# A state space layer: an eighth state buffer, with step size rows in Y's buffer and one buffer for B's values

## What was changed

`hb` gets an eighth buffer. The first three states of a group now use buffers 0 to 2 in even groups and 3 to 5 in odd ones, the kept ones 6 and 7. A scan of a third state waits for the transpose of six transposes before, no longer for that of three before. The reduction that keeps the last column of three states now reads them in their own order, so that `carry_of` loses its permutation; the wait that guards it moves from the third scan of a group to the first scan of the group after. To make room, `dte` (dt's rows on their way to HBM) becomes a part of `ysb`, Y's buffer in SBUF, and `Bt`, B's values, has one buffer instead of two. `ln_small` therefore waits until GpSimd has read `ysb` and until BD of the stretch before is built, and the copy of Y waits until the step size rows are stored.

```diff
--- before.py
+++ after.py
@@ -129,9 +129,8 @@
         st = sb("st", [128, 8], F32)
         st1 = sb("st1", [128, NW * NTB, 4], F32)
         dtp = sb("dtp", [128, T], BF16)
-        dte = sb("dte", [128, 128], BF16)
         Ct = [sb("Ct_a", [128, NTB, NT], BF16), sb("Ct_b", [128, NTB, NT], BF16)]
-        Bt = [sb("Bt_a", [128, NS, NTB, 2], BF16), sb("Bt_b", [128, NS, NTB, 2], BF16)]
+        Bt = sb("Bt", [128, NS, NTB, 2], BF16)
         diagm = sb("diagm", [128, 128], mybir.dt.int16)
         BD = sb("BD", [128, NS, NTB, 128], BF16)
         CD = sb("CD", [128, NT, NTB, 128], BF16)
@@ -148,11 +147,12 @@
         sz = [sb("sz_a", [128, T], BF16), sb("sz_b", [128, T], BF16)]
 
         dA = [sb("dA_" + c, [128, T], F32) for c in "abcd"]
-        hb = sb("hb", [128, 7, T], BF16)
+        hb = sb("hb", [128, 8, T], BF16)
         hT = [sb("hT_" + c, [128, NTB, 128], BF16) for c in "abcd"]
         carry = sb("carry", [128, NJ * NS], F32)
         ysb = sb("ysb", [128, T], F32)
         Cev = ysb[0:4, 0:64].bitcast(BF16)
+        dte = ysb[:, 64:128].bitcast(BF16)
         Cev0 = ysb[0:4, 512:1024].bitcast(BF16)
 
         ygt = sb("ygt", [128, NJ, 128], BF16)
@@ -213,14 +213,12 @@
 
             odd = g // 4 % 2
             if kept(g % NS):
-                return 5 + odd
-            return (3, 4, 2)[g % 4] if odd else g % 4
+                return 6 + odd
+            return 3 * odd + g % 4
 
         def carry_of(g):
 
             j, n = g // NS % NJ, g % NS
-            if n % 4 < 3 and g // 4 % 2 == 1:
-                return j * NS + n // 4 * 4 + (1, 2, 0)[n % 4]
             return j * NS + n
 
         NOQ = (NW - 1) * NJ
@@ -494,7 +492,7 @@
                     if n == 13 and ts is not None:
                         sync.wait_ge(aSM, ts - NTB + 1)
                         sync.dma_start(out=h_C_of(ts), in_=Cev).then_inc(qCS, 16)
-                        sync.dma_start(out=h_dt[ts // NTB][:, tok(ts % NTB)], in_=dte[:]).then_inc(qDS, 16)
+                        sync.dma_start(out=h_dt[ts // NTB][:, tok(ts % NTB)], in_=dte).then_inc(qDS, 16)
 
             sync.wait_ge(pX, NG)
             for u in (6, 7):
@@ -918,16 +916,18 @@
                 scalar.activation(out=st1[:, i, 3:4], in_=st[:, 4:5], func=AF.Exp, bias=cns[:, 3:4])
                 scalar.activation(out=st1[:, i, 0:1], in_=st[:, 4:5], func=AF.Exp, scale=-0.5).then_inc(aRS, 1)
 
-            def ln_small(i):
+            def ln_small(i, s):
                 wb = (i // NTB) % 2
                 scalar.wait_ge(pLN, i - NTB + 1)
+                scalar.wait_ge(gYG, s)
                 if i > NTB:
                     scalar.wait_ge(qDS, 16 * (i - NTB))
-                scalar.copy(out=dte[:], in_=M1[:, 0:128])
+                scalar.copy(out=dte, in_=M1[:, 0:128])
                 scalar.wait_ge(qCS, c_stored(i - 1))
                 scalar.copy(out=Cev, in_=M1[0:4, 160:288])
                 scalar.copy(out=Ct[wb][:, i % NTB, :], in_=M1[:, 128:140])
-                scalar.copy(out=Bt[wb][:, :, i % NTB, :], in_=M1[:, 140:156].unsqueeze(2).to_broadcast([128, NS, 2])).then_inc(aSM, 1)
+                scalar.wait_ge(vBD, 4 * (i // NTB))
+                scalar.copy(out=Bt[:, :, i % NTB, :], in_=M1[:, 140:156].unsqueeze(2).to_broadcast([128, NS, 2])).then_inc(aSM, 1)
 
             def rstd_two(P):
 
@@ -961,7 +961,7 @@
                 if P < 2:
                     scalar.copy(out=Cev0[:, two(P)], in_=pYt[0:4, 512:768])
                 scalar.copy(out=Ct[0][:, pair, :], in_=both[:, :, 0:12])
-                scalar.copy(out=Bt[0][:, :, pair, :].rearrange("p n t r -> p t n r"),
+                scalar.copy(out=Bt[:, :, pair, :].rearrange("p n t r -> p t n r"),
                             in_=both[:, :, 12:28].unsqueeze(3).to_broadcast([128, 2, NS, 2])).then_inc(aSP, 1)
 
             def take_x(p, h):
@@ -1072,6 +1072,7 @@
                             scalar.wait_ge(qCS, 16)
                         if lnsmall_step(s - 1) is not None:
                             scalar.wait_ge(qCS, c_stored(lnsmall_step(s - 1)))
+                            scalar.wait_ge(qDS, 16 * (lnsmall_step(s - 1) - NTB + 1))
                         if s >= 2:
                             scalar.wait_ge(gYG, s - 1)
                         scalar.copy(out=ysb[:], in_=pYt[:]).then_inc(aYS, 1)
@@ -1104,7 +1105,7 @@
                         nst += 1
                         last_T = t1
                     if n == 13 and ts is not None:
-                        ln_small(ts)
+                        ln_small(ts, s)
                     if n == 14 and t2 is not None:
                         scalar.wait_ge(gT2, t2 + 1)
                         rstd(st2[:, 5:6], st2[:, 3:4], st2[:, 4:5], st1[:, t2, 3:4], aR2, t2)
@@ -1181,7 +1182,7 @@
                 vector.wait_ge(aSP, P + 1)
                 vector.tensor_tensor(out=BD[:, :, pair, :].bitcast(mybir.dt.int32),
                                      in0=diagm[:].bitcast(mybir.dt.int32).unsqueeze(1).unsqueeze(1).to_broadcast([128, NS, 2, 64]),
-                                     in1=Bt[0][:, :, pair, :].bitcast(mybir.dt.int32).to_broadcast([128, NS, 2, 64]),
+                                     in1=Bt[:, :, pair, :].bitcast(mybir.dt.int32).to_broadcast([128, NS, 2, 64]),
                                      op=ALU.bitwise_and).then_inc(vBD, 1)
 
             vector.wait_ge(qID, 16)
@@ -1222,7 +1223,7 @@
                 four = slice(4 * b, 4 * b + 4)
                 vector.tensor_tensor(out=BD[:, four, :, :].rearrange("p n t c -> p (n t) c").bitcast(mybir.dt.int32),
                                      in0=mask.unsqueeze(1).to_broadcast([128, 4 * NTB, 64]),
-                                     in1=Bt[w % 2][:, four, :, :].rearrange("p n t c -> p (n t) c").bitcast(mybir.dt.int32).to_broadcast([128, 4 * NTB, 64]),
+                                     in1=Bt[:, four, :, :].rearrange("p n t c -> p (n t) c").bitcast(mybir.dt.int32).to_broadcast([128, 4 * NTB, 64]),
                                      op=ALU.bitwise_and).then_inc(vBD, 1)
 
             def scan(g):
@@ -1233,11 +1234,11 @@
                 tc = t_count(g)
                 if kept(n) and g >= 8:
                     vector.wait_ge(pYK, g // 4 - 1)
-                before = tc - (3 if n % 4 == 2 else 6)
+                before = tc - 6
                 if not kept(n) and before >= 0:
                     vector.wait_ge(qH[before % NH], 16 * (before // NH + 1))
-                if n % 4 == 2 and g >= 4:
-                    vector.wait_ge(vK, tiny + min(g // 4, NB - 4 * NJ))
+                if n % 4 == 0 and g >= 8:
+                    vector.wait_ge(vK, tiny + min(g // 4 - 1, NB - 4 * NJ))
                 if w >= 1 and kept(n):
                     vector.wait_ge(gKC, (g - NJ * NS) // 4 + 1)
                 first = 0.0 if w == 0 else carry[:, carry_of(g):carry_of(g) + 1]
@@ -1248,7 +1249,7 @@
 
                 vector.wait_ge(vS, g0 + 3)
                 c0 = g0 // NS % NJ * NS + g0 % NS
-                b0 = min(hb_of(g0), 2)
+                b0 = hb_of(g0)
                 vector.tensor_reduce(out=carry[:, c0:c0 + 3], in_=hb[:, b0:b0 + 3, T - 1:T],
                                      axis=mybir.AxisListType.X, op=ALU.max).then_inc(vK, 1)
```

## The computation

```python
xn = layernorm(x)
# the selective scan layer, on xn
proj = einsum('bld,od->blo', xn, W_in)
x_s, z, B_s, C_s, dt = split(proj, ...)
x_s = silu(causal_conv4(x_s, conv_w) + conv_b)
dt = softplus(dt @ W_dt.T + b_dt)
A = -exp(A_log)
# for each token t, channel d, state n:
#   h = exp(dt*A) * h + dt * B_s * x_s
#   y = sum over n of h * C_s
y = (y + x_s * D) * silu(z)
attn = layernorm(xn + y @ W_out.T) * ln_g + ln_b
# the dense part, on xn too
ffn = (xn @ CB.T) * (SCB / 127) + bias
return x + attn + ffn
```

## The kernel as it stood

| quantity | value |
|---|---|
| time, median of 3 runs | 2571.24 us (2556.48 to 2577.63) |
| the profiled execution | 2567.14 us |
| its span (slowest core, core 7) | 2565.6 us |
| spans of cores 0 to 7 | 2546.1, 2555.7, 2548.6, 2560.7, 2543.7, 2536.2, 2556.6, 2565.6 us |
| VectorE busy (core 7) | 2426.4 us, 95% |
| TensorE matmul busy | 2148.2 us, 84% |
| ScalarE busy | 2031.4 us, 79% |
| GpSimd busy | 1640.6 us, 64% |
| mean granted TensorE clock, by core | 0.952 to 0.962 |

### One profiled run, no edit

How to read it: one execution, slowest core, us unless ns; L and a number is a source line. 1 busy time by engine, 2 the same in 40 slices (tenths; PEclk the granted TensorE clock), 3 DMA queues, 4 the chain that set the end, 5 groups by cost and what they waited for, 6 DMA issues and landing times.

```text
span 2565.6 us, 61439 instructions; the slowest of 8 cores (2536.2 to 2565.6 us)
## 1 busy us (share of the span) xinstructions
PE 2148.2 (84%) x20096; PEld 1408.7 (55%) x20096; DVE 2426.4 (95%) x1349; ACT 2031.4 (79%) x2395; POOL 1640.6 (64%) x1471
## 2 busy tenths in 40 slices
PE   6777878777888898898788898888788898889888
PEld 4555555555555555555455565555555555555553
DVE  7999999899999999999999999999999999999967
ACT  6788888777788878888688888878867888888822
POOL 3655565446766766766886666767696666665663
PEclk9899999898899999999999999999999999999989
DMA  7999999988999999999999999999988999998794
GB/s 149 140 172 172 182 183 173 147 154 174 196 187 192 211 187 200 192 198 203 186 208 186 195 186 190 205 189 204 201 166 174 198 186 192 188 184 181 153 229 137
DMA packets 1106317, 471.32 MB, mean 184 GB/s; under 512 B 1031380, under 2 KB 1037780, under 8 KB 1106008
## 3 DMA queue, kind: packets, MB, share of 16 engines
q1 hardware_dynamic: 1082536, 412.07, 85.8%
q0 software_dynamic: 22752, 55.13, 10.8%
q10 hardware_dynamic: 720, 0.19, 0.0%
HBM read 207.48 MB, written 57.18 MB: 103 GB/s over the span
## 4 chain that ended last, share of the span: by engine, by line
PE 25%; DVE 20%; issue 18%; DMA 15%; ACT 10%; POOL 8%; SPq 3%; DVEq 1%; ACTq 0%; POOLq 0%
DVE hb L1244 19%; PE pM_t L652 8%; PE pM_t L787 3%; DMA hT_a<-hb 3%; PE pY_t L635 3%; PE pX_b L613 3%; DMA hT_d<-hb 3%; ACT dA_c L1039 3%; SPq L377 2%; POOL hb L1366 2%; DMA hT_b<-hb 2%; PE pX_a L613 2%; DMA xres<-x 2%; ACT dA_d L1039 2%; PE pM_t L684 1%
## 5 line engine op out<-in xcount | busy, mean ns | idle before, releaser
L1366 POOL TENSOR_TENSOR hb<-hb,Cbc 128x1024 bf16<-128x1024 bf16 x256 | 544.0, 2125 | 152.9 <-DVE hb L1244 123.8
L1244 DVE TENSOR_TENSOR_SCAN hb<-dA_c,carry,pX_a 128x1024 bf16<-128x1024 f32 x192 | 447.8, 2332 | 42.7 <-DMA hT_c<-hb 18.9
L1244 DVE TENSOR_TENSOR_SCAN hb<-dA_b,carry,pX_b 128x1024 bf16<-128x1024 f32 x192 | 447.7, 2332 | 4.8 <-PE pX_b L613 3.0
L1244 DVE TENSOR_TENSOR_SCAN hb<-dA_a,carry,pX_a 128x1024 bf16<-128x1024 f32 x192 | 445.7, 2321 | 4.3 <-PE pX_a L613 2.5
L1244 DVE TENSOR_TENSOR_SCAN hb<-dA_d,carry,pX_b 128x1024 bf16<-128x1024 f32 x192 | 445.8, 2322 | 2.0 <-PE pX_a L613 0.8
L652 PE MATMUL pM_t<-xnT,wx 128*128 128x512 bf16 x1024 | 281.8, 412 | 14.6 <-DMA xnT<-h_xnT 7.4
L652 PE MATMUL pM_t<-xnT,wz 128*128 128x512 bf16 x1024 | 265.7, 394 | 1.2 <-ACT ff L1061 0.8
L613 PE MATMUL pX_b<-BD,dtuT_a 128*128 128x128 bf16 x2048 | 164.5, 226 | 85.9 <-DVE hb L1244 83.8
L613 PE MATMUL pX_b<-BD,dtuT_b 128*128 128x128 bf16 x2048 | 168.9, 229 | 72.9 <-DVE hb L1244 70.5
L613 PE MATMUL pX_a<-BD,dtuT_b 128*128 128x128 bf16 x2048 | 161.8, 224 | 65.0 <-DVE hb L1244 54.6
L613 PE MATMUL pX_a<-BD,dtuT_a 128*128 128x128 bf16 x2048 | 159.4, 222 | 67.3 <-DVE hb L1244 59.0
(11 more groups left out here) (343 smaller groups left out, 5361.9 us busy)
## 6 DMA issues: line engine op xcount, KB each, us to landing
wo_a<-h_WoU SPq DMA_DIRECT2D x25, 512.0 KB, 4.6
wo_b<-h_WoU SPq DMA_DIRECT2D x25, 512.0 KB, 4.8
wo_c<-h_WoU SPq DMA_DIRECT2D x25, 512.0 KB, 4.6
wo_d<-h_WoU SPq DMA_DIRECT2D x25, 512.0 KB, 5.0
wo_e<-h_WoU SPq DMA_DIRECT2D x25, 512.0 KB, 4.9
wo_f<-h_WoU SPq DMA_DIRECT2D x25, 512.0 KB, 4.3
ff<-x POOLq DMA_DIRECT2D x24, 512.0 KB, 5.4
wx<-h_Wx SPq DMA_DIRECT2D x48, 256.0 KB, 3.1
```

The costliest lines, as they stand in the source:

```text
L1244: vector.tensor_tensor_scan(out=hb[:, hb_of(g), :], data0=dA[g % NE][:], data1=pXt[g % 2][:], initial=first, op0=ALU.mult, op1=ALU.add).th ...
L1366: gpsimd.tensor_tensor(out=h, in0=h, in1=Cbc[:, k, :], op=ALU.mult).then_inc(gH, 1)
```

## Expected

VectorE, 95% busy, bounds it; only idle before scans returns. Core 7 gains 30 us to 2536, core 0 reaches about 2537; the slowest core lands near 2543, some 23 under profile, so 2571.24 becomes 2548 us, range 2532 to 2568.

## On the chip

Run time stayed within half a per cent, down by 0.49%.

| | time | profiled execution | its span | spans of cores 0 to 7 |
|---|---|---|---|---|
| before | 2569.38 us median of 15 runs | 2567.14 us | 2565.6 us | 2546.1 ... 2565.6 us, mean 2551.7 us |
| after | 2551.26 us median of 15 runs | 2551.0 us | 2549.5 us (core 1) | 2543.0, 2549.5, 2527.9, 2545.2, 2526.7, 2529.1, 2534.3, 2549.4, mean 2538.1 us |

The ratio is 0.9951, with a 95% interval of 0.9932 to 0.9970: the kernel became faster by about 12.6 us (8 to 17 us), half a per cent. A median over all runs includes a few in which one die was slowed, which the ratio leaves out, so the ratio is the better measure.

The account below looks back on a forecast made before the run.

Parts of the forecast that it names:

- Which waits would go: Before third-state scans, 69.6 us idle: transpose waits could go; 18.1 us for X and 3.0 + 3.5 us for exponentials stay.
- The moves as free: Moving step size rows and B's values adds waits only on GpSimd's earlier product and old builds, priced at zero.
- The feared wait of ScalarE on GpSimd's product with Y: The step size copy waits for GpSimd's product, holding up ScalarE's exponentials in 24 steps; part of the 2580 us case.
- The size, first term: 30 of 41.4 us on core 7: Scans' transpose waits on slowest core 7, 41.4 us in 29 cases: 30 us gained, 2565.6 to 2536 us.
- The size, second term: waits on X held constant: At third-state scans, the 18.1 us of waits for X's matmuls is not removed by another buffer.
- The next limit as TensorE's wait for the same transposes: TensorE, four scans behind, already waits 21.3 us for transposes and holds up the next X after perhaps 10 us.
- the worst cases: Latest transposes, up to 13.5 us after issue against 4.2 us for most; their waits were to stay in part.
- The other side, 2580 us: Strongest counter-case: late transposes stop TensorE instead and the step size copy delays ScalarE's exponentials; time about 2580 us.

Follow-up runs that it names:

- the order with Y one scan later: The changed kernel with TensorE taking transposed states five scans behind, not four, and a step's last kept state one scan later: 2669.24 us, ratio 1.0407 to the kernel before.

## Looking back

### Why the prediction was right in its direction and its range, and too high in its gain

The forecast was 2548 us, 23 us below the time it started from; 2551.26 us was measured, with a gain of about 12.6 us by the ratio of 0.9951 (0.9932 to 0.9970). That the two times lie 3 us apart is partly luck: by the ratio, the 2571.24 us that the forecast started from would have become 2558.6 us. The gain is the better test, and it is about half of the forecast.

**The main cause of the outcome** is the scans' wait for the transpose that last read the third state's single buffer. With all else of the change in place and only that wait put back, the kernel took 2563.1 us, a ratio of 0.9993 (0.9975 to 1.0012) to the kernel before, and the scans waited 24.5 us for transposes again, mean over the cores. The change took these waits from 22.7 to 6.3 us a core by the names in the profile, and at scans 2 and 6 of a step, where they were 6.0 and 12.5 us, to zero. Sorted by which of a scan's own three inputs (the transpose, its X from TensorE, its exponentials) ended last, they went from 25.8 us to nothing. The gain is only half a per cent because most of that time came back as waits on X, 34.0 us before and 50.1 us after.

**Which waits would go.** The prediction took the waits on transposes ahead of the third state's scans as the gain and left those on X and on the exponentials. This was right for the transposes, all of whose waits went, and for the exponentials, 11.6 us before and 10.2 us after, mean over the cores. It held X constant, which was wrong, as said below.

**The moves as free.** Right. With seven buffers and only the step size rows in Y's buffer and one buffer for B's values, the ratio was 1.0001 (0.9986 to 1.0016). The feared wait of ScalarE on GpSimd's product with Y did not show in the time, nor in ScalarE's waits on GpSimd, 24.3 us before and 22.4 us after the whole change, mean over the cores.

**The size, first term: 30 of 41.4 us on core 7.** The prediction sized the gain on the slowest core of one profile. That core was the slowest and had the most of these waits in that execution, though its transposes took the usual 4.2 us in the median. Its 41.4 us stood against a mean of 22.7 us, and the waits of a core change from one execution to the next: with the old wait put back, core 7 had 17.5 us and core 3 had 37.3 us. The mean reduction was 22.7 - 6.3 = 16.4 us by the names, 25.8 us by what ended last.

**The size, second term: waits on X held constant.** This step failed. By the profile's names the waits on X grew from 32.5 to 42.0 us, mean over the cores, so that 9.5 of 16.4 us came back; by what ended last they grew from 34.0 to 50.1 us, 16.1 of 25.8 us. The size is uncertain, as it stands on one profile each: with the old wait put back, X's share was 38.5 us, so that 11.6 of 24.8 us came back. A stop of VectorE had also been time in which TensorE caught up: TensorE's own waits for a scan to free a PSUM buffer fell by 278.5 - 260.1 = 18.4 us. With that slack gone, other late arrivals reach the scans. They appear at scans 0, 3, 6, 7 and 9 of a step, where 5.6 us became 18.6 us; with the old wait put back, these five had 9.1 us, so the surest part is at scans 6, 7 and 9, from 3.1 us there to 11.1 us with the change. That the growth comes with the removed wait, that run shows. That the lost slack is the way it comes is read from rows, of two pairs of kernels: where GpSimd added the residual later, the eighth buffer again took 18.8 us from TensorE's waits for scans (299.1 to 280.3 us) and added to the waits on X (33.8 to 43.8 us by what ended last). All waits ahead of scans fell by some 9 us a core (68.4 to 59.5 us). VectorE's other waits fell by 3.1 us and its busy time by 1.3 us, which with the 8.9 us makes 13.3 of the 13.5 us by which the mean span fell, in one profile each; the times give 8 to 17 us.

**The next limit as TensorE's wait for the same transposes.** The prediction named TensorE, which takes each transpose four scans behind, as what would keep part of the worst cases. TensorE it is, but nothing shows that those transposes hold it where it counts. With its wait loosened by one transpose (and fixed weights multiplied in place of the states, which leaves them out of y), its waits on them fell from 11.5 to 4.1 us and the kernel was no faster than the changed one (0.9967, 0.9942 to 0.9991, against 0.9951), while it then waited 44.0 us, not 34.2 us, for GpSimd's product with C. With GpSimd's product moved ahead of the residual that waits for its load, TensorE waited 11.6 us for it and the ratio became 0.9924 (0.9901 to 0.9948); the same move with seven buffers gave 0.9978 (0.9961 to 0.9994). So the late product costs 0.2% with seven buffers; with eight the quotient says 0.3%, which is not clear of the noise by itself. The buffer brings half a per cent with or without it. What else holds X back after the change was not taken apart; 43.8 us of waits on X are left where the product is early. The Trainium skill says in "Trainium Architecture — The Big Picture", section "Inside one NeuronCore", that each engine has an instruction stream of its own and that engines meet only through semaphores. The trace agrees: at 774 us of the changed kernel TensorE stood still for 5.10 us at GpSimd's product, with the next X behind it in its stream, though nothing of that X depends on the product.

**The other side, 2580 us.** It had TensorE stopped by the transposes, and ScalarE by the step size copy, which would hold up the exponentials. Neither grew: TensorE waited 12.0 us for the states' transposes before and 11.5 us after, and the scans waited 11.6 and 10.2 us for the exponentials, means over the cores.

### What to carry to other kernels

When one buffer of a rotation is reused sooner than the others, the idle time ahead of its writer names the gain; take it as a mean over the cores, not from the slowest core of one profile (41.4 us there, 22.7 us in the mean). Then expect a good part of it back, here about half (9.5 of 16.4 us by the profile's names, 16.1 of 25.8 us by what ended last), from the next engine in line. That engine's own idle time (278.5 us, down by 18.4 us) shows how much it had been living on the stops. Where an instruction waits for several things, compare their ends before believing the one that is named: a later transpose on the same semaphore was named for 6.3 us, and X for 96.5 us that were ScalarE's. Before giving a consumer a later place in the order, look for what hangs on its last piece: the order with Y one scan later cost 4%, while loosening the wait itself cost nothing clear of the noise.

### What the runs showed of the hardware

The issue of a transpose is itself uneven. SyncE's instruction takes 1.22 us in the median and up to 6.4 us on core 1 after, and one that took 6.25 us, that of dt*u (TensorE's other input for X), landed 14.2 us after its issue and held the first scan of a step for 6.42 us, the longest wait of a scan there. A line of the states' transposes on the same core (duration ns min/median/max):

```profile
L375 SPq DMA_TRANSPOSE hT_c<-hb x192: 1215/1226/6404, 52.9 to 2448.8; - x192
```

The wait of the scan, with TensorE's ahead of it:

```profile
506.06 6.25 SPq L487 DMA_TRANSPOSE dtuT_b<-dtu  x1
...
520.50 1.01 PE L611 MATMUL pX_a<-BD,dtuT_b 128*128 128x128 bf16 x8 [5.91 <-DMA dtuT_b<-dtu]
...
521.83 2.29 DVE L1245 TENSOR_TENSOR_SCAN hb<-dA_a,pX_a 128x1024 bf16<-128x1024 f32 x1 [6.42 <-PE pX_a L611]
```

What makes an issue long was not tried.
